# Attention and experts on one core: direct copies of the first head pair on two queues, products that bridge the wait, matching laid around Pool's work, the index table in eight groups of products

### What does this kernel compute?

```python
xn = _layernorm(x, axis=-1)
# attention, B, S, E, H = 4, 1024, 128, 16, D = 8
q, k, v = split_heads(xn @ Wq + bq), split_heads(xn @ Wk + bk), split_heads(xn @ Wv + bv)
weights = softmax(einsum('bhqd,bhkd->bhqk', q, k) / sqrt(D))
attn = merge_heads(einsum('bhqk,bhkd->bhqd', weights, v)) @ Wo + bo
# experts
topk_vals, topk_idx = top_k(xn @ router_w.T, 2)
g = sigmoid(topk_vals); g = g / (g.sum(-1) + 1e-10)
for e in range(8):
    ge = sum(where(topk_idx == e, g, 0), -1)
    out += ge * ((silu(xn @ w_gate[e]) * (xn @ w_up[e])) @ w_down[e])
x + attn + out
```

### What does the change do?

What it does, part by part:

- The first pair no longer goes through DRAM: 16 copies (`copy_part`: 8 partitions, both of q and k, one chunk) go straight from the staging tile to `qk[0]`, 10 issued by SP ahead of the stores, 6 by ACT. `load_pair(0)` falls away. The staging tile is laid out anew, so that one copy can take a q part and a k part.
- Chunk 1's q and k are projected before both v; the bias column is made between the norms of chunks 0 and 1, from a semaphore of its own (`bias_in`); `GAP` = 4 products stand ahead of the first projection, `BRIDGE` becomes 22; statistics of batch 2 move ahead of `upper`.
- POOL sets only the first pair's pads at once; the other twelve memsets wait until chunk 1's low parts are made.
- Chunk 2 joins the slots, so all six chunks are spread; fills stand in the first three slots only; the routing begins two units later (units -3 to 8).
- The four tile pieces of the matching stand two by two in units 9 and 10, nothing in 11 to 14, the eight place pieces in 15 to 22.
- The index table is made in eight groups of 8 products in units 16 to 23, in a bank of ACT's four, copied out by ACT in unit 24 and finished by DVE in unit 25 (`make_idx`).

```diff
-BRIDGE = 28
+GAP = 4
+BRIDGE = 22
-CHUNK_AT = {(-LX, 0): [(_job, 2) for _job in ("turn", "lg", "q", "k", "v")]}
-for _c in range(3, NC):
-    for _job, _slot in (("turn", 2 * (_c - 3)), ("lg", 2 * (_c - 3) + 1), ("q", 3 * (_c - 2)), ("k", 3 * (_c - 2) + 1), ("v", 3 * (_c - 2) + 2)):
+CHUNK_AT = {}
+for _c in REST:
+    for _job, _slot in (("turn", 2 * _c - 1), ("lg", 2 * _c), ("q", 3 * _c - 1), ("k", 3 * _c), ("v", 3 * _c + 1)):
-ROUTE_AT = {r - 5: r for r in range(12)}
+ROUTE_AT = {r - 3: r for r in range(12)}
-MATCH_AT = {7 + i: i for i in range(12)}
-IDX_AT = 24
+MATCH_AT = {9: (0, 1), 10: (2, 3)} | {15 + i: (4 + i,) for i in range(8)}
+IDX_AT = range(16, 24)
...
+        def copy_part(engine, c, h, n):
+
+            first = 4 + 4 * (c % 2)
+            of = (slice(first, first + 3, 2), slice(first + 1, first + 4, 2), slice(first, first + 4, 3), slice(first + 1, first + 3))[n]
+            engine.dma_start(qk[0][64 * h + D * n:64 * h + D * n + D, :, c * CH:(c + 1) * CH].bitcast(F32),
+                             stage[h * D:(h + 1) * D, of, :]).then_inc(qk_in[0], 16)
...
+            sp.wait_ge(hi_ready, 2)
+            for h in range(2):
+                copy_part(sp, 0, h, 0)
+            sp.wait_ge(lo_ready, 2)
+            for n in range(1, 4):
+                for h in range(2):
+                    copy_part(sp, 0, h, n)
+            sp.wait_ge(lo_ready, 4)
+            for n in range(2):
+                copy_part(sp, 1, 0, n)
             store_parts(0)
             store_parts(1)
-            for p in range(NQ - 1):
+            for p in range(1, NQ - 1):
                 load_pair(p)
...
-            for s in range(NQ):
+            def pads(s):
...
+            pads(0)
...
+            pool.wait_ge(xn_ready, 2 * TPC)
...
+            pool.wait_ge(lo_ready, 4)
+            for s in range(1, NQ):
+                pads(s)
...
             act.wait_ge(hi_ready, 4)
-            act.dma_start(k_dram[:, 2, :, CH:2 * CH], hi_st[:, 1, 1, :]).then_inc(parts_stored[1], 16)
+            copy_part(act, 1, 1, 0)
+            act.wait_ge(lo_ready, 4)
+            for h, n in ((1, 1), (1, 2), (1, 3), (0, 2), (0, 3)):
+                copy_part(act, 1, h, n)
...
+            dve.wait_ge(bias_in, 16 * 3)
+            dve.tensor_scalar(bcol[:, 3:4], bcol[:, 0:1], SCALE, None, ALU.mult).then_inc(const_step, 1)
             norm(1)
...
+            for _ in range(GAP):
+                pe.matmul(ps[:, 6, 0:P], ident[:, :], ident[:, :], start=True, stop=True)
             project("q", 0, wq)
             project("k", 0, wk)
-            project_v(0)
             project("q", 1, wq)
             project("k", 1, wk)
+            project_v(0)
             project_v(1)
```

More of the change, by code:

```diff
@@ L98, in plain @@
             order.append(job)
-    for job in (("turn", 0), ("turn", 1), ("q", 0), ("k", 0), ("v", 0), ("q", 1), ("k", 1), ("v", 1)):
+    for job in (("turn", 0), ("turn", 1), ("q", 0), ("k", 0), ("q", 1), ("k", 1), ("v", 0), ("v", 1)):
         plain(job)
@@ L122, in numbers @@
             x_no["ranks",] = len(x_no)
-        if u == IDX_AT:
-            x_no["idx",] = len(x_no)
+        if u == IDX_AT[0]:
+            opened.append(("idx",))
+        if u == IDX_AT[-1]:
+            filled.append(("idx",))
+        if u == IDX_AT[-1] + 1:
+            read.append(("idx",))
         for a in range(2):
@@ L171, in build @@
         probs = sb("probs", [P, NPB, 2, 2, CH])
-        stage = sb("stage", [P, 3, 2, 2, CH])
-        qk_st, hi_st, lo_st = (stage[:, k] for k in range(3))
-        in_tiles = (stage[:, :, :, :, :].rearrange("p k s z t -> p (k s z t)").bitcast(BF16)[:, 0:2 * NT * 2 * TILES]
+        stage = sb("stage", [P, 12, CH])
+        qk_st = stage[:, 0:4, :].rearrange("p (s z) t -> p s z t", s=2)
+        parts = stage[:, 4:12, :].rearrange("p (s z k) t -> p s z k t", s=2, z=2)
+        hi_st, lo_st = (parts[:, :, :, k, :] for k in range(2))
+        in_tiles = (stage[:, :, :].rearrange("p n t -> p (n t)").bitcast(BF16)[:, 0:2 * NT * 2 * TILES]
                     .rearrange("p (k n w t) -> p k n w t", k=2, n=NT, w=2))
@@ L296, in store_parts @@
                 sp.wait_ge(hi_ready, 2 * c + 2)
-                for k in (0, 2) if c != 1 else (0,):
+                for k in (0, 2):
                     sp.dma_start(k_dram[:, k, :, t], hi_st[:, s, 1, :]).then_inc(parts_stored[c], 16)
@@ L665, in _ @@
                     take_expert(*EXPERT_AT[u])
+                if u == IDX_AT[-1] + 1:
+                    act.wait_ge(s_filled, s_full("idx"))
+                    act.activation(idx_two, ps[:, BANK_OF["idx",], 0:2 * TILES], ACT.Copy).then_inc(s_read, 1)
                 if u == LOGITS_AT:
@@ L942, in _ @@
                 if u in MATCH_AT:
-                    i = MATCH_AT[u]
-                    if i < 4:
-                        match_tiles(i)
-                    else:
-                        match_places(i - 4)
-                if u == IDX_AT:
-                    take_idx()
+                    for i in MATCH_AT[u]:
+                        if i < 4:
+                            match_tiles(i)
+                        else:
+                            match_places(i - 4)
+                if u == IDX_AT[-1] + 2:
+                    make_idx()
                 if u in SUM_AT:
@@ L1044, in ranks, with slot_rows @@
                           start=True, stop=True).then_inc(x_filled, 1)
-            def slot_rows():
-                bank = x_room(X_NO["idx",])
-                pe.wait_ge(places_ready, 8)
+            def slot_rows(i):
+                bank = s_room("idx") if i == 0 else BANK_OF["idx",]
+                pe.wait_ge(places_ready, i + 1)
                 pe.wait_ge(tiles_ready, 4)
-                for k in range(2):
-                    for n in range(NT):
-                        mm = pe.matmul(ps[:, bank, 0:2 * TILES], at_places[:, k, n, :], in_tiles[:, k, n, :, :].rearrange("p w t -> p (w t)"),
-                                       start=(k == 0 and n == 0), stop=(k == 1 and n == NT - 1))
-                mm.then_inc(x_filled, 1)
+                k = i // 4
+                for n in range(8 * (i % 4), 8 * (i % 4) + 8):
+                    mm = pe.matmul(ps[:, bank, 0:2 * TILES], at_places[:, k, n, :], in_tiles[:, k, n, :, :].rearrange("p w t -> p (w t)"),
+                                   start=(i == 0 and n == 0), stop=(i == 7 and n == NT - 1))
+                if i == 7:
+                    mm.then_inc(s_filled, 1)
             def x_room(i):
@@ L1077, in find_max @@
                 if qt == 0 and h == 0 and k == 0:
[L1078 to L1079 removed]
+                    pe.wait_ge(qk_in[p % NQ], loads_done(p))
+                    pe.wait_ge(pads_ready, 4 * min(p + 1, NQ) + 2 * max(p - NQ + 1, 0))
                 bank = x_room(X_NO["max", x, h, k])
```

61 lines of the change are left out of this document (27 added, 34 removed).

### What does the profiler show before the change?

The page is one execution under the profiler, slowest core; times in us unless marked ns, Lnnn a source line. Parts: engine busy times, 40 slices in busy tenths (PEclk is TensorE's granted clock), DMA queues, the critical chain, the costliest instruction groups (busy, mean ns, idle before and its releaser), DMA issues.

```text
span 906.7 us, 20365 instructions
## 1 busy us (share of the span) xinstructions
PE 858.5 (95%) x6773; PEld 488.6 (54%) x6773; DVE 749.1 (83%) x1381; ACT 692.8 (76%) x1525; POOL 479.7 (53%) x678
## 2 busy tenths in 40 slices
PE   8987766899999999999999999999999999999997
PEld 6744222245555565556556565555555565555542
DVE  6489999978888878888888878888888878888844
ACT  3543545668888888888888888888888888888896
POOL 8141053025666656666666656666666656666530
PEclk9998688999999999999999999999999999999999
DMA  5875050112433333233243333333323333332216
GB/s 159 188 231 184 2 122 25 31 40 62 96 83 84 83 78 77 65 79 74 71 95 84 84 83 78 79 71 81 75 64 91 83 82 86 80 87 54 52 17 186
DMA packets 86200, 78.04 MB, mean 86 GB/s; under 512 B 11416, under 2 KB 75680, under 8 KB 86064
## 3 DMA queue, kind: packets, MB, share of 16 engines
q1 hardware_dynamic: 72416, 66.49, 26.8%
q0 software_dynamic: 12672, 9.59, 8.2%
q10 hardware_dynamic: 1008, 0.66, 0.3%
HBM read 56.65 MB, written 21.69 MB: 86 GB/s over the span
## 4 chain that ended last, share of the span: by engine, by line
PE 86%; DVE 12%; ACT 1%; issue 1%; DMA 0%; ACTq 0%; DVEq 0%
PE ps L1081 27%; PE ps L1096 26%; PE ps L1071 9%; PE ps L1138 8%; DVE maxima L875 6%; PE ps L1126 4%; PE ps L1131 3%; PE ps L1109 2%; PE ps L982 1%; DVE xnT L857 1%; PE ps L1154 1%; PE ps L1103 1%; PE ps L987 1%; DVE stage L848 1%; PE ps L993 1%
## 5 line engine op out<-in xcount | busy, mean ns | idle before, releaser
L875 DVE TENSOR_REDUCE maxima<-ps 128x1 f32<-128x512 f32 x1024 | 639.7, 682 | 100.4 <-PE ps L1081 93.2
L589 ACT ACTIVATE probs<-ps 128x512 f32<-128x512 f32 x1024 | 540.3, 602 | 142.8 <-PE ps L1071 127.2
L1081 PE MATMUL ps<-qk 64*128 64x512 f32 x1024 | 421.0, 475 | 34.6 <-DVE maxima L875 33.7
L1071 PE MATMUL ps<-qk 64*128 64x512 f32 x1024 | 380.2, 456 | 0.0
L1081 PEld LDWEIGHTS ps<-qk 64*128 64x128 f32 x1024 | 187.4, 188 | 225.2 <-DVE maxima L875 182.9
L1096 PE MATMUL ps<-probs,v_all 128*9 128x512 f32 x2048 | 271.5, 603 | 1.7 <-ACT o_sb L595 1.1
L484 POOL DMA_INDIRECT acc<-result,idx x72 | 119.3, 1657 | 134.2 <-issue 125.6
L1138 PE MATMUL ps<-xg_T,gu_w 64*128 64x128 f32 x1152 | 189.0, 284 | 0.4
L1071 PEld LDWEIGHTS ps<-qk 64*128 64x128 f32 x1024 | 173.2, 186 | 10.0 <-ACT probs L589 8.0
L1138 PEld LDWEIGHTS ps<-xg_T,gu_w 64*128 64x128 f32 x1152 | 159.7, 186 | 22.7 <-PE ps L1138 2.8
L447 POOL DMA_INDIRECT xg<-rows,idx x72 | 72.9, 1012 | 55.9 <-issue 42.8
(11 more groups left out here) (150 smaller groups left out, 615.0 us busy)
## 6 DMA issues: line engine op xcount, KB each, us to landing
gu_w<-L_ffn_w_gate SPq DMA_DIRECT2D x72, 128.0 KB
gu_w<-L_ffn_w_up SPq DMA_DIRECT2D x72, 128.0 KB
dn_w<-L_ffn_w_down SPq DMA_DIRECT2D x72, 128.0 KB
qk<-q_parts SPq DMA_DIRECT2D x126, 64.0 KB
qk<-k_parts SPq DMA_DIRECT2D x126, 64.0 KB
k_parts<-stage SPq DMA_DIRECT2D x23, 256.0 KB, 3.3
q_parts<-stage SPq DMA_DIRECT2D x16, 256.0 KB, 3.5
rows<-x_sb SPq DMA_DIRECT2D x1, 2112.0 KB, 10.4
```

Of the source, the lines that this page charges most:

```text
L589: act.activation(probs[:, u % NPB, q, h, :], ps[:, BANK_OF[job], :], ACT.Exp).then_inc(s_read, 1)
L875: dve.tensor_reduce(maxima[:, p % 2, qt, h, k:k + 1], ps[:, x_bank(i), :], AX.X, ALU.max, negate=True).then_inc(x_read, 1)
L1071: pe.matmul(ps[:, bank, :], t[r, 1, kt * P:(kt + 1) * P], t[r, 0, q * CH:(q + 1) * CH], start=True, stop=True).then_inc(s_filled, 1)
L1081: pe.matmul(ps[:, bank, :], t[r, 0, qt * P:(qt + 1) * P], t[r, 1, k * CH:(k + 1) * CH], start=True, stop=True).then_inc(x_filled, 1)
```

### What were the times without the change?

| what | value |
|---|---|
| median of 3 runs | 910.55 us (909.55 to 911.73) |
| the profiled execution's own time | 908.43 us |
| span of the profiled execution | 906.7 us |
| PE busy | 858.5 us (95%) |
| DVE busy | 749.1 us (83%) |
| ACT busy | 692.8 us (76%) |
| POOL busy | 479.7 us (53%) |
| mean granted TensorE clock | 0.977 |

### What happened to the run time?

Change in run time: -0.79%.

The changed kernel takes 902.46 us (median of 6 runs, 901.44 to 906.67), the kernel before 909.82 us beside it (909.28 to 911.73): a ratio of 0.9921, 95% interval 0.9900 to 0.9943. The forecast was 902.8 us. The profiled execution took 901.54 us, with a span of 899.8 us and a mean clock of 0.977.

The account below looks back on a forecast made before the run. PE was taken to bound a rigid block from unit 28 on, with DVE the limit from 59.0 us until then. Terms -8.0 + 5.4 + 0 - 5.2 = -7.8 us gave 900.6, plus 2.1 a median of 902.8; range 895 to 908.5.

Parts of the forecast that it names:

- the 2.1 us put in between the profiled execution and the median: Whole kernel: the runs' median 910.55 us lay 2.1 above the profiled execution, so 900.6 became a forecast of 902.8.
- The start, -8.0: Before the first maxima: first reduce at 27.2 instead of 35.18 us, with the copies' landing at 25 hidden behind the bridge.
- copies late: Rival at the start: at half of 131 GB/s the first product waits until about 30 us; 905.5 us, chance 0.14.
- The start of 29.5 us: Start priced from the skill page's 54 GB/s for 8 partitions, an estimated 9.6 us for the copies' 512 KB.
- Units -11 to -1, +5.4: Eleven units before unit 0 now hold six chunks and routing parts 0 to 2: 46.0 against 40.6 us.
- Nine routing units, 0: Routing parts 3 to 11: DVE sets 37.8 us as before, the same instructions two units later, so no change.
- slower: Rival in the nine routing units: lower clock throughout, 5.3 instead of 4.2 us a unit, +9.9; 912.7 us, chance 0.07.
- The matching, -5.2: Units 9 to 27: two units' reduces less -4.9, burst -3.9, collisions -5.5 and +7.1, lower clock +2.0.
- The burst: Matching: 64 index products, 4.17 us with DVE idle, spread in groups of eight; -4.4 and +0.5, so -3.9 us.
- Collisions gone: Rival in the matching: tile pieces and split slip in between POOL's instructions, 7.1 and 2.0 fall away; 893.7 us, chance 0.15.
- -5.5 and +7.1: Matching, DVE against POOL: 5.5 us of old waits go; new waits from unit 10's pieces to unit 13 cost 7.1.
- The +2.0 for the lower clock in units 13 and 14: Matching: after PE's idle time of over 5 us the clock stays low and DVE hides nothing; +2.0 us (0 to 4).

Follow-up runs that it names:

- e12_all: Changed kernel plus POOL held out of units 10 to 12, SP's stores behind the landed copies, WARM 27 and BRIDGE 25; 894.89 us, ratio 0.9832.
- e4_pool_waits: Changed kernel with POOL's tile numbers begun behind the fourth tile piece, their second half behind unit 12's split; median 896.25 us, ratio 0.9854.
- e6_one_a_unit: Changed kernel with one matching piece in each of units 9 to 20 instead of paired tile pieces; ratio 0.9898.
- e9_split_free: Changed kernel with POOL's first tile-number instruction behind the fourth tile piece, the other three behind unit 12's split; ratio 0.0029 (2.6 us) above e4_pool_waits.
- e11_stores_wait: Changed kernel with SP's stores of chunks 0 and 1 held until all sixteen copies have landed; ratio 0.0023 lower, intervals overlapping.
- e8_three_queues: Changed kernel with four of SP's ten copies issued by POOL on its own queue; first product 1.0 us later, counted from DVE's last difference.
- e1_burst: Changed kernel with all 64 index products put together in unit 23 again; ratio 0.0039 (3.5 us) higher.
- e10_cover: Changed kernel with more idle-time products on PE, WARM 27 instead of 24 and BRIDGE 28 instead of 22; ratio 0.0020 (1.8 us) lower, intervals overlapping.
- e5_no_gap: Changed kernel with GAP = 0, no products between the second "turn" and the first q projection; ratio 0.9925 against 0.9921.
- e2: Changed kernel without the direct copies, the first pair stored to and loaded from DRAM as before; ratio 0.0076 (6.9 us) higher.
- e3: Changed kernel with all sixteen pads set by POOL at once, as before; ratio 0.0032 (2.9 us) higher, intervals overlapping.

### Why was the prediction right?

The time came as forecast, 902.46 against 902.8, but that it came so near is in part luck. The sum by its terms was -6.75 against -7.8: two terms fell short, two gave more. And the 2.1 us put in between the profiled execution and the median were 0.9 this time (901.54 and 902.46), which made up for that shortfall. Of the signs named as right, the norms, unit 28 and the absence of an idle time of 3.9 us near unit 24 came as said. The first reduce (29.63 us, not 26 to 28.5), PE's bridge without a gap, unit 0 (76.61 instead of near 73 us) and the split of 5 us or more (2.93 us) did not. One sign of being wrong came, the gap on PE ahead of the first product.

**The start, -8.0, measured -5.55: the step that failed.** The norms gave what was said (2.2 us where 2.0 stood). What failed is the overlap: the copies were to land at 25 us, "hidden behind the bridge" that lets PE start at 26.8 us. PE was ready at 27.6 us, 0.8 late, and the copies landed at 29.10. In every version with the direct copies but e12_all (0.03 us) PE waited 0.29 to 2.51 us for them. Against the prediction's own steps the copies lost 4.1 us: 1.4 because the split ended later (20.36 instead of 19.0 us), 2.1 in ACT's issues behind it (4.4 us instead of 2.3), 0.6 in the landing.

The split began at 16.02 instead of 14.5 us, because in this execution the `GAP` products and the first projections ran at the lower clock. The rows had shown that: the first q took 1.91 us in the kernel before, too, and the split waited 1.83 us for ACT; the 14.5 was taken from the statistics alone. In three executions with the same start that kept the clock there (e4_pool_waits, e6_one_a_unit, e9_split_free) the split began at 14.50 to 14.57 us and the first reduce came at 27.48 to 28.17. So 1.5 to 2.1 of the 2.4 us that the start missed is that, and with the clock up 27.2 was nearly right. The issues: 0.4 us each, taken from ACT's loads, was 0.77 on SP and 0.82 on ACT. The rate was the far bound of the two weighed: the changed kernel moved 66 GB/s at a DMA share of 0.45 from 22 to 24 us, other versions with two queues 68 to 74 at 0.45 to 0.49, about half of the 131 at a share of 1.05 that was taken. So the rival *copies late* was half right: PE waited 1.49 us, of which the stores made 0.2 to 1.0 (e11_stores_wait). A third queue moved no more (e8_three_queues), with the stores starting sooner.

The Trainium skill, page "SBUF — State Buffer", section "Can I just issue two DMAs to hit both halves?", says that transfers issued at once on different partitions share the same engines; e8_three_queues agrees, with 68 GB/s from three queues and 66 from two. The start of 29.5 us that was estimated from its 54 GB/s was the closest of the three prices, though the measured rate is higher and the lower clock made much of that delay. The four ports that the prediction sees in the earlier trace rows would be, by the same page of the Trainium skill, an estimate of 109 GB/s; the row has 131, so it does not confirm that figure.

**Units -11 to -1, +5.4, measured +6.37** (46.98 against 46.0). The three units with routing took 16.10 us, as forecast; units -8 to -5 4.2 each. The 1.2 us put in for waits behind the first products were 1.0 too few: unit -9 took 4.19 where the prices gave 3.1.

**Nine routing units, 0, measured -0.62.** DVE was busy 35.19 of 37.10 us at a mean clock of 0.78. The rival *slower* had its condition only in part (a mean of 0.78 is a mixture of both levels, not the lower one throughout) and not its price: DVE, not PE, set these units.

**The matching, -5.2, measured -6.95.** The burst holds (e1_burst, 3.5 us). The collisions were right in kind and size: 19.97 us from unit 10 to unit 13 against 19.2. POOL's chain is the one that was priced: 4 x 4.04 and 2.4 us for the two pieces, 18.6 us, and it took 18.64, from 118.79 to 137.43; unit 13 starts 1.2 us behind its end. But the loss did not fall where it was said. The split was to wait for POOL's third and fourth instructions; instead POOL's second got in between the two tile pieces, which lost 4.5 us, the split lost 2.4, and DVE stood 1.64 us for PE ahead of unit 12. e9_split_free, with all but POOL's first instruction moved away, takes 13.85 us there, so POOL's work cost 6.1 of the 7.1 us put in. *Collisions gone* is out. Whether the pairs were a good trade is another question: -5.5 and +7.1 make them a loss of 1.6 us, and e6_one_a_unit bears that out (0.8 us less without them).

The +2.0 for the lower clock in units 13 and 14 is missing in this execution: they took 2.90 and 2.69 us. The reason given for it, that the clock was low in the kernel before where PE had stood idle for over 5 us, is not in the rows: there PE's longest idle time ahead of unit 28 is 3.9 us. With the change PE stood idle for 7.13 us; the clock was low from 124.8 to 135.0 us, during that wait and in the work behind it, and was up again when unit 13 began:

```profile
124.80:135.00 10.20, 5.20 (x22) 1.66 (x26) 8.56 (x9) 2.32 (x5) 8.76 (x3) 0.50 0.00 0
138.60:144.20 5.60, 4.54 (x31) 1.65 (x33) 4.98 (x10) 2.93 (x6) 0.84 (x1) 1.00 0.03 7
```

The term is there in others: in e10_cover, whose matching is the same, DVE waits in units 13 and 14 for PE:

```profile
136.89 2.48 DVE L913 TENSOR_REDUCE maxima<-ps 128x1 f32<-128x512 f32 x4
141.34 2.48 DVE L913 TENSOR_REDUCE maxima<-ps 128x1 f32<-128x512 f32 x4 [1.97 <-PE ps L1118]
144.80 1.29 DVE L913 TENSOR_REDUCE maxima<-ps 128x1 f32<-128x512 f32 x2 [0.98 <-PE ps L1118]
```

The two units take 7.92 us there, 2.3 more, and units 9 to 27 take 77.55; the forecast was 77.0. Of the eight versions with this matching, five paid 1.1 to 2.6 us in units 13 and 14 (e1, e5, e8, e10, e11) and three did not (the changed kernel, e2, e3). So 2.0 is a term that some executions pay and some do not, and the profiled one didn't. That is luck: it made units 13 and 14 some 1.4 us shorter than the forecast. Units 10 to 12 (0.8) and the burst (0.4) took 1.2 back, so some 1.5 of the 1.75 us by which the matching came out better than said belong to no term; DVE's idle times of 0.75 and 0.83 us in the kernel before, which no term counted, are a candidate that no run tests. The 1.75 made good most of the start's miss.

The reduces' 2.48 us beside POOL agree with the same page of the Trainium skill, section "Who interferes with whom": it says that a reduce never contends with POOL, while a two-input vector operation on SBUF contends with POOL's reads.

**Open.** What decides in which execution the clock falls at 12, at 28 or at 138 us was not settled. With PE idle for 1.14 and 0.43 us between 9.1 and 11.9 us it fell in the changed kernel; in e4_pool_waits, with 0.60 and 0.43, it did not, and fell at 33 to 37 us instead. At 12 us PE's idle times ahead of it were in all longer where it fell (1.57 us in the changed kernel, 1.65 in e8_three_queues) than where it did not (1.45 in e9_split_free, 0.85 in e6_one_a_unit); that is a comparison of executions, and no run set the idle time alone. The clock stayed up at the start with the fillers (e10_cover, e12_all) and also without them (e6_one_a_unit, e11_stores_wait).

### What carries over to other kernels?

A matching piece or a split that met a 4 us POOL instruction here waited until that ended, and the two engines took turns, so that such waits chained: start POOL's long instructions only where the vector engine has reduces ahead of it, and look at what the last of them will meet (e9_split_free). Price a transfer by rows with the same number of partitions and the same neighbours, not by the nearest load. And give a term that hangs on the clock as one which some executions pay: one profiled execution may show it or not. Last, hold a forecast against its signs, not its time alone: here the time was right to 0.3 us while four of the signs failed.

### What did the runs show of the hardware that was not expected?

Copies of 8 partitions within SBUF took 0.77 us an issue on SP and moved 66 to 74 GB/s with two queues, where loads of 16 partitions from DRAM moved 131. A split of 16 numbers a partition took 0.54 us without POOL (0.17, 0.18, 0.19) and 2.93 beside it. Waits of PE of 1.4 to 2.4 us ahead of the first product were followed by the lower clock in some executions (e4_pool_waits, e5_no_gap, e9_split_free), where the wait cost not itself alone but up to 2.4 us more in a unit behind. In others they were not (the changed kernel, 1.49 us; e8_three_queues, 2.51 us).
